# A transformer block on one core: the filling of 32 key rows, and the place of one score product in the attention loop

**Trace summary.** How to read it: one execution, slowest core, us unless ns; L and a number is a source line. 1 busy time by engine, 2 the same in 40 slices (tenths; PEclk the granted TensorE clock), 3 DMA queues, 4 the chain that set the end, 5 groups by cost and what they waited for, 6 DMA issues and landing times.

```text
span 519.7 us, 7791 instructions
## 1 busy us (share of the span) xinstructions
PE 413.0 (79%) x2252; PEld 221.5 (43%) x2252; DVE 388.7 (75%) x841; ACT 236.6 (46%) x439; POOL 54.3 (10%) x103
## 2 busy tenths in 40 slices
PE   2605999997912899999999999999996506999995
PEld 2501557774501344333333333333443402557773
DVE  6698859897803887888888888888655598768884
ACT  2400443333301116777777777777775201543332
POOL 5510001120000001000000000000002510011100
PEclk9999999999675657999999999999999655999999
DMA  6000001210405480111111111110010000011212
GB/s 164 1 0 1 1 30 62 61 34 28 178 26 194 139 325 27 43 53 45 42 41 41 41 41 41 41 41 1 7 58 0 0 0 2 1 33 58 62 30 81
DMA packets 24935, 26.96 MB, mean 52 GB/s; under 512 B 3778, under 2 KB 16594, under 8 KB 24850
## 3 DMA queue, kind: packets, MB, share of 16 engines
q1 hardware_dynamic: 24912, 26.67, 16.2%
HBM read 17.05 MB, written 9.45 MB: 51 GB/s over the span
## 4 chain that ended last, share of the span: by engine, by line
PE 58%; DVE 21%; issue 11%; DMA 6%; ACT 2%; POOL 1%; SPq 0%; DVEq 0%; POOLq 0%; ACTq 0%
PE ps L1160 12%; PE ps L1134 11%; DVE neg_max L808 8%; PE ps L1150 5%; PE ps L1036 5%; DMA parts_dram<-part_lo 5%; DVE probs L746 4%; PE ps L1019 3%; PE ps L1051 3%; PE ps L1021 2%; PE ps L1020 2%; PE ps L1052 2%; PE ps L961 2%; PE ps L1169 2%; PE ps L1142 2%
## 5 line engine op out<-in xcount | busy, mean ns | idle before, releaser
L808 DVE TENSOR_REDUCE neg_max<-ps 128x1 f32<-128x512 f32 x256 | 163.4, 685 | 36.5 <-PE ps L1134 34.8
L597 ACT ACTIVATE probs<-ps 128x512 f32<-128x512 f32 x256 | 137.1, 592 | 57.4 <-PE ps L1150 56.2
L1134 PE MATMUL ps<-stacks 63*128 63x512 f32 x256 | 88.7, 522 | 27.1 <-DMA stacks<-parts_dram 20.3
L1134 PEld LDWEIGHTS ps<-stacks 63*128 63x128 f32 x256 | 35.5, 197 | 104.1 <-DVE neg_max L808 74.8
L1150 PE MATMUL ps<-stacks 64*128 64x512 f32 x256 | 70.5, 419 | 0.5 <-ACT probs L597 0.5
L1160 PE MATMUL ps<-probs,v_ext 128*32 128x512 f32 x512 | 69.0, 612 | 0.0
L523 ACT CAST stacks<-ps 128x512 fp32r<-128x512 f32 x32 | 17.2, 589 | 67.5 <-PE ps L1000 67.5
L1150 PEld LDWEIGHTS ps<-stacks 64*128 64x128 f32 x256 | 34.1, 191 | 13.4 <-ACT probs L597 10.4
L769 DVE TENSOR_TENSOR vae_and_gates<-heads_out,ps 128x512 f32<-128x512 f32 x32 | 21.9, 687 | 20.6 <-ACT heads_out L531 18.4
L746 DVE TENSOR_TENSOR probs<-slot_row,slot 128x1024 f16<-128x1024 f16 x32 | 36.5, 1221 | 0.1
L451 POOL TENSOR_TENSOR w_lo<-w_gu,w_hi 128x512 fp32r<-128x512 f32 x16 | 20.5, 1288 | 149.7 <-ACT w_hi L510 149.7
(11 more groups left out here) (150 smaller groups left out, 560.2 us busy)
## 6 DMA issues: line engine op xcount, KB each, us to landing
stacks<-parts_dram SPq DMA_DIRECT2D x64, 128.0 KB, 2.4
parts_dram<-part_hi SPq DMA_DIRECT2D x8, 512.0 KB, 4.6
parts_dram<-part_lo SPq DMA_DIRECT2D x8, 512.0 KB, 5.5
w_gu<-in_L_ffn_Wg_dram SPq DMA_DIRECT2D x16, 128.0 KB, 2.1
w_gu<-in_L_ffn_Wu_dram SPq DMA_DIRECT2D x16, 128.0 KB, 2.2
wd_sb<-in_L_ffn_Wd_dram SPq DMA_DIRECT2D x16, 128.0 KB, 2.3
x<-in_L_attn_x_dram SPq DMA_DIRECT2D x4, 256.0 KB, 3.8
out_dram<-x SPq DMA_DIRECT2D x4, 256.0 KB, 2.9
```

The source lines that it names most:

```text
L597: nc.scalar.activation(probs[:, u // HG, u % HG, :], ps[:, RING + ring_bank(step, u), :], ACT.Exp, scale=SCORE_SCALE).then_inc(probs_ready, 1)
L808: nc.vector.tensor_reduce(neg_max[:, g, qt, col:col + 1], ps[:, ring_bank(step, u), :], AX.X, ALU.max, negate=True).then_inc(max_taken, 1)
L1134: nc.tensor.matmul(ps[:, ring_bank(step, u), :], q_stack[rows, g, pp, chunk(qt)], k_stack[rows, g, pp, :], start=True, stop=True).then_inc ...
```

**Old kernel.**

- time, median of 3 executions: 522.78 us (521.08 to 523.35)
- profiled execution: 521.46 us, span in the trace 519.7 us
- PE busy: 413.0 us, 79% of the span
- DVE busy: 388.7 us, 75%
- ACT busy: 236.6 us, 46%
- chain that ended last: PE 58%, DVE 21%, issue 11%, DMA 6%
- `turn_max` of one step to that of the next: 12.35 us (208.21 to 220.56 us)
- the two zero fills: issued at 115.64 and 116.75 us, 496.0 KB each
- granted TensorE clock, 150 to 165 us / 215 to 395 us: 0.50 / 1.00

**Reference program.**

```python
x = x + 0.5 * ffn(layernorm(x))                      # gather, gate/up/down products, scatter
# attention, on layernorm(x)
aperture, expression = sigmoid(x @ Wa + ba), sigmoid(x @ We + be)
inner, outer, v = heads(x @ Wi), heads(x @ Wo), heads(x @ Wv)          # (4, 16, 512, 8)
attn = softmax(einsum('bhqd,bhkd->bhqk', inner, outer) / sqrt(8))
attn = attn * aperture[..., :, None] * expression[..., None, :]
attn = attn / (attn.sum(-1, keepdims=True) + 1e-8)
converged = einsum('bhqk,bhkd->bhqd', attn, v)       # then rotated, scaled, and @ Wout
x = x + attention
x = x + 0.5 * ffn(layernorm(x))
```

**Modification.** The 31 rows of zeros and the row of ones of each half are now one transfer of 32 rows, from a DRAM tensor of 32 rows that holds them all and that is written near the start of the program, ahead of the loads of later experts. In the attention loop `max_scores` of unit 2k + 1 is issued ahead of `products` and `turn_heads` of the same turn instead of behind them.

```diff
-        zero_row_dram = nc.dram_tensor("zero_row_dram", [1, G * PAIRS * S], F32, kind="Internal").ap()
+        k_rows_dram = nc.dram_tensor("k_rows_dram", [TILE - ROWS, G * PAIRS * S], F32, kind="Internal").ap()
...
+            sp.wait_ge(consts_made, 7)
+            quarter_rows = k_rows_dram.rearrange("r (q n t) -> (r q) n t", q=4, t=S // 2)
+            sp.dma_start(quarter_rows, zeros[:].bitcast(F32).unsqueeze(1).broadcast_to([P, 4, S // 2])).then_inc(k_rows_stored, 16)
+            sp.wait_ge(k_rows_stored, 16)
+            sp.wait_ge(ones_row_made, 1)
+            sp.dma_start(k_rows_dram[TILE - ROWS - 1:TILE - ROWS].rearrange("r (a t) -> r a t", t=64),
+                         ones_row[:].unsqueeze(1).broadcast_to([1, G * PAIRS * S // 64, 64])).then_inc(k_rows_stored, 16)
...
-            sp.wait_ge(consts_made, 7)
-            zero_floats = zeros[0:2 * G * PAIRS].bitcast(F32)
-            sp.dma_start(zero_row_dram.rearrange("a (p t) -> (a p) t", t=S // 2), zero_floats).then_inc(zero_row_stored, 16)
-            sp.wait_ge(zero_row_stored, 16)
-            sp.wait_ge(ones_row_made, 1)
+            sp.wait_ge(k_rows_stored, 32)
             sp.wait_ge(gate_up_done[0], 2 * MI * E)
             for jj in range(2):
-                at = TILE * jj + MAX_ROW
-                sp.dma_start(k_stack[at:at + 1].bitcast(F32).rearrange("r g pp (a t) -> r (g pp a) t", t=64),
-                             ones_row[:].unsqueeze(1).broadcast_to([1, G * PAIRS * S // 64, 64])).then_inc(k_rows_filled, 16)
-                sp.dma_start(k_stack[TILE * jj + ROWS:at].bitcast(F32).rearrange("r g pp t -> r (g pp t)"),
-                             zero_row_dram.broadcast_to([MAX_ROW - ROWS, G * PAIRS * S])).then_inc(k_rows_filled, 16)
+                sp.dma_start(k_stack[TILE * jj + ROWS:TILE * jj + TILE].bitcast(F32).rearrange("r g pp t -> r (g pp t)"),
+                             k_rows_dram).then_inc(k_rows_filled, 16)
...
+                    if has_max:
+                        max_scores(n + 2, step + 2, 2 * k + 1)
                     if k == 1 and not first:
                         products(n - 1, (g - 1) % G, C - 1)
                     if k in (3, 5, 7):
                         products(n, g, k // 2 - 1)
                     if not first and k == TURN_AT:
                         turn_heads(n - 1, g - 1, n + (2 if has_next else 1))
-                    if has_max:
-                        max_scores(n + 2, step + 2, 2 * k + 1)
```

More of the change, by code:

```diff
@@ L186, in macaron_block @@
         attention_consts = sem("attention_consts")
-        ones_row_made, zero_row_stored, k_rows_filled = sem("ones_row_made"), sem("zero_row_stored"), sem("k_rows_filled")
+        ones_row_made, k_rows_stored, k_rows_filled = sem("ones_row_made"), sem("k_rows_stored"), sem("k_rows_filled")
         x_loaded = [sem(f"x_loaded{b}") for b in range(B)]
@@ L1209, in _ @@
             pe.wait_ge(xnT_ready[1], B)
-            pe.wait_ge(k_rows_filled, 64)
+            pe.wait_ge(k_rows_filled, 32)
             first_maxima(0, range(RING))
```

**Outcome.** New time over old: 0.9369, so faster.

| | before | after |
|---|---|---|
| median of four executions | 522.15 us (521.08 to 523.35) | 489.23 us (488.75 to 489.82) |
| ratio after / before | | 0.9369, 95% interval 0.9344 to 0.9395 |
| profiled execution, span | 521.46 us, 519.7 us | 489.82 us, 488.1 us |
| store of the low parts of batch 0, time on the chain | 24.14 us | off the chain: issued from 136.74 us, awaited and landed before 141.02 us |
| first maximum product | 165.19 us | 145.34 us |

The stage in front of attention in the kernel after. The columns are the window in us, then the busy time of PE, PEld, DVE, ACT and POOL with the number of instructions, the granted TensorE clock, the DMA share and GB/s. They answer to the earlier trace rows.

What follows compares the result with a forecast made beforehand. The prediction put the time in two places, the start of attention (a store behind fills on one DMA engine) and the loop's chain between value products: 522.8 - 18.6 - 3 - 11 = 490.2 us, predicted as 490 us, range 482 to 500.

Steps and rivals of the forecast that it cites:

- The main cause, the fill: Start of attention: two fills of 31 rows queue on one DMA engine; 32 rows spread over sixteen, gone in a few microseconds.
- The price of the store: Start of attention: the store of batch 0's low parts falls from 24.1 to 5.5 us, saving 18.6 us.
- The clock: Stage of first maxima: TensorE hardly idles, so its clock should stay up, saving 3 us more.
- The loop: Attention loop: joined score and maximum products save 0.8 us a step over 14 steps, 11 us.
- the one that priced the pair: Attention loop: take off 0.37 us for one score product, put back 0.1, so 0.25 us each, four times a step.
- the sum: Whole kernel: 522.8 - 18.6 - 3 - 11 = 490.2 us.

**Why the prediction was right, and where a step of it was not.**

The prediction said 490 us (482 to 500); 489.23 us was measured, 32.9 us less than before.

**The main cause, the fill: right, and shown.** The kernel before filled 31 rows of zeros in each half of the 128-row key tile with one transfer; the change fills 32 rows, the row of ones among them. The step read the DMA share of 0.06, one of sixteen engines, during a 24.14 us store as two fills of 31 rows queued on one engine, and said that 32 rows would spread. With the new fill alone the kernel took 499.85 us, 22.0 us less than the 521.86 us beside it. Two more kernels, one execution each, tell the number of rows from the source: 32 rows, still all from the single zero row, took 499.14 us; 31 rows, each from its own DRAM row, took 521.76 us, with a share of 0.06 at 145 to 150 us and a store of 24.33 us. So 31 against 32 rows is what counts. That writing the rows to DRAM early costs nothing was right as far as these times tell: without it 499.14 us, with it 499.54 to 501.18 us.

The Trainium skill's page "DMA: Bandwidth & Descriptors", section "Why a DMA increments its semaphore by 16 and not by 1", says that a copy issued by the sync engine uses the largest number of engines up to 16 that divides the slowest dimension of both sides, which is 1 for 31 rows and 16 for 32. By that rule the trace agrees: share 0.06 with 31 rows, 0.65 and more with 32. Its section "Queues, rings and completion order" says that on each DMA engine descriptors are consumed in ring order; the store that took 24 us behind the fill, for its share of the one busy engine, fits that, though no run looked at the engines one by one.

**The price of the store: size right, what ends the wait wrong.** The term was 24.1 - 5.5 = 18.6 us, with the maxima starting at 146.6 us, as soon as a store of 5.5 us would let them. They started at 145.34 us, 19.85 us earlier. The store was over by 141.02 us and off the chain; TensorE's own projections, which run until then, set the start.

**The clock: size about right, reason half wrong.** The prediction took 3 us for a clock that "should stay up". From the first maximum product to the first score product on the chain the time fell from 30.93 to 28.68 us, 2.25 us. All of it lies at the very front: the first three maximum products took 0.70 instead of 1.19 us, and the projections of the last batch 1.92 instead of 3.66 us, at a clock of 1.00 from 145 to 150 us. The clock did not stay up: it was 0.57 in the next 5 us and 0.50 from 155 to 175 us, although TensorE's records fill most of that time.

**The loop: size nearly right, mechanism largely wrong.** Each of the eight turns of a step has two maximum products; the change issues the second of them ahead of the value products, which follow in every other turn, instead of behind. The prediction took 0.25 us for each joined pair of a score and a maximum product, four times a step, 0.8 us a step after a discount for VectorE, 11 us in all. With the new order alone the kernel took 512.08 us, 9.8 us less, and a step within the loop takes 11.94 instead of 12.40 us. But the four stretches from one group of value products to the next, counted from the value products of a step's last turn, fell by 0.38, 0.13, 0.00 and -0.05 us, not evenly. The step that failed is the one that priced the pair: 0.37 us for the lone score product, which the change was to hide, stands in one of the four stretches only; in the three others the score product in front of the value products adds 0.23 or 0.24 us in the trace before.

The largest term, which the sum did not hold, is a wait in the first stretch: the transposes of the maxima wait for VectorE's last maximum of the step. That maximum was multiplied behind the last value products, and the weight load of the transposes began 2.28 us after theirs; now it is multiplied ahead of them, and the load begins 1.66 us after. 0.62 us are won, and 0.24 us are given back behind them, where one maximum product more now stands.

In the second stretch the pair does save what was predicted: from the score product that got its bank to the value products 0.58 instead of 0.84 us. But that bank now comes free 0.13 us later, when ScalarE (two copies and an exponential) has finished, so 0.13 us are left. In the third TensorE runs from one product to the next in both kernels, and the four products ahead of the transposes of the heads take 0.67 us in either order. In the fourth, in the step read for this, a maximum product still waits 0.26 us for VectorE, which has the small operations on the heads between its maxima, and a score product 0.29 us for ScalarE. In the first step, where no heads are turned, the stretch from k = 3 to k = 5 fell from 2.93 to 2.74 us: 0.10 us by the pair, and 0.09 us because an exponential (0.61 us) ends the wait there and not a maximum (0.70 us).

**Luck in the sum.** That 490 us came within 1 us of 489.23 us is partly luck. The start was 1.25 us better than its term and the clock 0.75 us worse; in the loop the twelve middle steps gave 6.71 us, 0.56 us each instead of 0.8 us, and what lies before and behind these twelve gave the rest of the 9.5 us.

**Where a rival theory of mine fell too.** I then held that the one early product of the last turn brings the loop's gain by itself. With only that product early (and the new fill) the kernel took 498.55 us, with all the others early but not that one 497.06 us, against 499.85 us with none and 489.23 us with all. The first of these is not clear of the time with none. In the traces four steps of the loop took 49.86, 49.62, 50.35 and 48.10 us. With the last turn alone, the stretch to the transposes won 0.62 us, but the stretch ahead of it got a fifth maximum product and lost 0.56 us, as VectorE needs 0.6 to 0.7 us for each and the ring holds three. The gain needs every turn moved.

**What stays open.** In the traces, the part from the first score product on the chain to the end fell by 9.5 us: 1.37 us up to the `turn_max` of 208.21 us before and 184.74 us after, 6.71 us in the next twelve steps, 0.90 us up to the last turn of the combined heads, 0.52 us behind it. Of the 6.71 us, the last step of each pass of the hardware loop gave more than the others: 13.1 us before (245.41 to 258.54 us) became 12.3 us (220.54 to 232.84 us). Its excess over the steps beside it is 0.7 to 0.8 us in the kernels that leave the last turn's maximum product behind the value products (the one before, the new fill alone, all turns but the last), and 0.4 us in those that issue it ahead (the one after, the new order alone, the last turn alone); why the turn of the loop costs that much in either case stays open. Nor was it tried what the halves of the order change in the first step, where the clock's return to 1.00 differed between the traces by up to 9 us.

**What to carry to other kernels.**

When a profile shows a DMA share of 0.06 and some 26 to 29 GB/s over tens of microseconds while a later, unrelated transfer is late, look for a large transfer ahead of it in the same queue and count its rows: here two transfers of 31 rows, issued by 117 us, were followed by a share of 0.06 or 0.07 until 160 us wherever nothing else was moved, and two of 32 rows landed 6.6 us after their issue. When a product is moved past another in a loop with a ring, count how many users of the ring fall between two fixed points: a move in one turn alone pays in the neighbouring stretch what it wins. And price a reordering stretch by stretch: in this step VectorE ended the wait in the first stretch, ScalarE in the second, TensorE itself had no wait in the third, and in the fourth it waited for both.

**What the runs showed of the hardware.**

- A transfer of 31 rows of 16 KB, written to SBUF from DRAM, ran at a DMA share of 0.06 to 0.08 and 26 to 29 GB/s, with a broadcast source and with distinct rows alike; 32 rows ran at 0.65 to 0.90 in the window from 115 to 120 us and landed 5.3 to 6.6 us after the issue (medians of two transfers of 512 KB).
- The granted clock of TensorE fell from 1.00 (145 to 150 us) to 0.50 (from 155 us) with TensorE busy for 4.43, 4.79 and 3.55 of 5 us in the windows; from 180 to 335 us it is 1.00 with 4.65 to 5.00 us of each window busy.
- The time at which the clock came back after this stage differed between kernels that differ only in the order within the loop: it was 1.00 from 180 us in the kernel after and 0.50 until 185 us with only the last turn moved, where four executions of one kernel spread from 495.82 to 500.6 us with mean clocks from 0.932 to 0.914.
- A score product on one half of the rows and a maximum product on the other half started within 0.01 us of each other (219.80 us, 0.50 us each, in the kernel after).
